# Two scan layers: fills of the scratch bank spread over the windows, the loop turned in mid-pass, copies of x and B in SBUF, and dx made on GpSimd

## The edit

One projection or transposition is put behind most windows, with the last x fill and two of the dx fills of an image moved into the image's own pass (`OWN`). A pass is cut in two at window 8 (`TURN`), and the loop body is now late half, whole pass, early half, so that it turns behind window 7 of an even image. ScalarE copies the turned B to `b_t` and x to `x_kept` in SBUF and so drains the bank; the four diagonals of B are made by VectorE from `b_t`, one each behind windows 16, 17, 18 and 20, and GpSimd makes dx from `x_kept`. The loads of the SyncE queue are put in another order. The computed values stay the same.

```diff
+OWN = ["x.2", "dx.1", "dx.2"]
+TURN = 8
...
-        3: ["norm"], 4: ["tail.0"], 5: ["tail.1"], 7: ["tail.2"], 9: ["de.0"], 10: ["de.1"], 11: ["de.2"],
-        13: ["bc"], 14: ["bt"], 17: ["x.0"], 19: ["dx.0", "x.1"], 21: ["dx.1", "x.2"], 23: ["dx.2"],
+        1: ["x.2"], 2: ["dx.1"], 3: ["norm"], 5: ["tail.0"], 6: ["dx.2"], 7: ["tail.1"], 9: ["tail.2"], 11: ["de.0"],
+        13: ["bc"], 14: ["bt"], 15: ["x.0"], 17: ["de.1"], 19: ["de.2"], 20: ["dx.0"], 21: ["x.1"],
     }
-    keep = lambda f: not first if f.startswith("tail") else not last
+    keep = lambda f: not first if f in OWN or f.startswith("tail") else not last
...
-FIRST_FILLS = ["norm", "de.0", "de.1", "de.2", "bc", "bt", "x.0", "dx.0", "x.1", "dx.1", "x.2", "dx.2"]
+FIRST_FILLS = ["norm", "de.0", "de.1", "de.2", "bc", "bt", "x.0", "x.1", "dx.0", "x.2", "dx.1", "dx.2"]
 MAIN_FILLS = flat(fill_order(False, False))
-TAILS = 3
+EARLY = len(MAIN_FILLS) - len(flat(fill_order(True, False)))
...
+        x_kept = sb("x_kept", [128, HALF])
         b_rows = sb("b_rows", [64, HALF])
+        b_t = sb("b_t", [128, 256])
...
-        def schedule(eng, prologue, main, tail):
+        def schedule(eng, prologue, early, late, tail):
+
             prologue(Batch(0, 0))
-            main(Batch(0, 0))
-            main(Batch(0, 1))
+            early(Batch(0, 0))
+            late(Batch(0, 0))
+            early(Batch(0, 1))
+            late(Batch(0, 1))
+            early(Batch(1, 0))
             last = batches // 2 - 1
             if last > 1:
                 with eng.Fori(1, last) as it:
-                    main(Batch(it, 0))
-                    main(Batch(it, 1))
-            main(Batch(last, 0))
-            main(Batch(last, 1))
+                    late(Batch(it, 0))
+                    early(Batch(it, 1))
+                    late(Batch(it, 1))
+                    early(Batch(it + 1, 0))
+            late(Batch(last, 0))
+            early(Batch(last, 1))
+            late(Batch(last, 1))
             tail(Batch(last, 1))
...
                 def load_delta(n, db):
                     sp.wait_ge(delta_made, n.count(3, db + 1))
+                    if db == 2 and not n.first:
+                        sp.sem_inc(delta_seen, 1)
+                        sp.wait_ge(decay_made, n.count(TILES_S, 0))
+                        sp.sem_inc(rep_free, 1)
                     for g in range(2):
...
                     load_c(n, 1)
+                    load_delta(n, 2)
+
+                def early(n):
                     load_c(n, 2)
-                    load_delta(n, 2)
-
-                def main(n):
-                    m = after(n)
                     load_c(n, 3)
                     if n.first:
                         load_residual(n)
+                    else:
+                        load_delta(n, 2)
+
+                def late(n):
+                    m = after(n)
+                    if not n.first:
+                        store(before(n))
                     if not is_last(n) and not is_last(m):
                         sp.wait_ge(xn_made, m.count(1, 1))
                         load(after(m))
                     if not n.first:
-                        store(before(n))
                         sp.wait_ge(out_stored, n.count(96, 0))
                         load_residual(n)
                     if not is_last(n):
+                        store_c(m)
                         load_delta(m, 0)
+                        sp.wait_ge(c_stored, m.count(32, 32))
+                        sp.sem_inc(c_store_seen, 1)
+                        load_c(m, 0)
                         sp.wait_ge(decay_made, n.count(TILES_S, 16))
                         sp.sem_inc(rep_free, 1)
                         load_delta(m, 1)
...
-                        store_c(m)
-                        sp.wait_ge(c_stored, m.count(32, 32))
-                        sp.sem_inc(c_store_seen, 1)
-                        load_c(m, 0)
                         load_c(m, 1)
-                        sp.wait_ge(decay_made, m.count(TILES_S, 0))
-                        sp.sem_inc(rep_free, 1)
-                        load_delta(m, 2)
-                        load_c(m, 2)
...
                     if w == 0:
-                        await_drained(pe, fill(n, "bt"))
+                        pe.wait_ge(diag_made, n.count(1, 1))
...
                 def turn_dx(n, db):
-                    await_drained(pe, fill(n, f"x.{db}"))
+                    pe.wait_ge(dx_made, n.count(3, db + 1))
...
-                    if db == 0 and not n.first:
-                        act.wait_ge(rep_loaded[2], n.count(64, 0))
...
+                def take_b(n):
+                    f = fill(n, "bt")
+                    await_fill(act, f)
+                    nc.scalar.activation(b_t[:, :], scratch[:, 0:256], ACT.Copy).then_inc(drained, 1)
+
+                def take_x(n, db):
 
                     f = fill(n, f"x.{db}")
                     await_fill(act, f)
                     nc.scalar.activation(in_order(y_sb[:, n.s, db, :]), by_lane(scratch[:, :]), ACT.Copy,
-                                         scale=d_skip[:, db:db + 1]).then_inc(skip_made, 1)
+                                         scale=d_skip[:, db:db + 1])
+                    if not (n.first and db == 0):
+                        act.wait_ge(dx_made, n.count(3, db))
+                    nc.scalar.activation(x_kept[:, :], scratch[:, :], ACT.Copy).then_inc(drained, 1)
...
-                def main(n):
+                def step(n, s):
                     last = is_last(n)
-                    for s in range(S_STEPS):
-                        if s < S_STEPS - 1:
-                            exps(n, s + 1)
-                        elif not last:
-                            exps(after(n), 0)
-                        if s == 1 and not last:
-                            square_mean(after(n))
-                        take_slot(n, 2 * s)
-                        if s == 2 and not last:
-                            normalise(after(n))
-                        take_slot(n, 2 * s + 1)
+                    if s < S_STEPS - 1:
+                        exps(n, s + 1)
+                    elif not last:
+                        exps(after(n), 0)
+                    if s == 1 and not last:
+                        square_mean(after(n))
+                    if s:
+                        take_slot(n, 2 * s - 1)
+                    take_slot(n, 2 * s)
+                    if s == 3 and not last:
+                        normalise(after(n))
...
-                def make_dx(n, db):
-                    dve.wait_ge(delta_made, n.count(3, db + 1))
-                    dve.wait_ge(skip_made, n.count(3, db + 1))
-                    view = lambda t: t.rearrange("p (k m) -> p k m", k=4)
-                    d = delta[:, db, :].rearrange("p (a k j) -> p k a j", a=4, k=4, j=32)
-                    made = nc.vector.tensor_tensor(dx[:, db, :].rearrange("p (k a j) -> p k a j", k=4, a=4, j=32),
-                                                   scratch[:, :].rearrange("p (k a j) -> p k a j", k=4, a=4, j=32), d, ALU.mult)
-                    made.then_inc(drained, 1)
-
                 def diagonals(n, npq):
 
                     if npq == 0:
-                        await_fill(dve, fill(n, "bt"))
-                    b = scratch[:, 0:256].rearrange("p (c m) -> p c m", c=16)[:, :, 2 * npq:2 * npq + 2]
+                        await_drained(dve, fill(n, "bt"))
+                    b = b_t[:, :].rearrange("p (c m) -> p c m", c=16)[:, :, 2 * npq:2 * npq + 2]
                     b = b[:, :, None, :].to_broadcast([128, 16, 32, 2])
                     m = lane[:, :].rearrange("p (j i) -> p j i", i=2)[:, None, :, :].to_broadcast([128, 16, 32, 2])
                     made = nc.vector.tensor_tensor(b_diag[:, n.s, npq].rearrange("p c a (j i) -> p (c a) j i", i=2), b, m, ALU.mult)
                     if npq == 3:
-                        made.then_inc(drained, 1)
+                        made.then_inc(diag_made, 1)
...
-                def main(n):
+
+                def window(n, w):
                     last = is_last(n)
-                    for w in range(S_WINDOWS):
-                        s, win = divmod(w, 2)
-                        scan(n, s, win, 0)
-                        scan(n, s, win, 1)
-                        if w == 3 and not n.first:
-                            keep_y(before(n), 2)
-                        if w in (11, 19):
-                            keep_y(n, w // 8 - 1)
-                        if not last:
-                            if w < 2:
-                                channel_stats(after(n), w)
-                            if w == 2:
-                                channel_moments(after(n))
-                            if w in (14, 15):
-                                diagonals(after(n), 2 * w - 28)
-                                diagonals(after(n), 2 * w - 27)
-                            if w in (18, 20, 22):
```

(160 more changed lines are left out.)

## The computation

```python
seq = x.reshape(B, C, L).transpose(0, 2, 1)          # L = 1024
proj = seq @ W_proj.T + b_proj
x_in = proj[..., :DIM]                               # DIM = 192
delta = proj[..., DIM:2 * DIM]
Bm = proj[..., 2 * DIM:2 * DIM + D_STATE]            # D_STATE = 16
Cm = proj[..., 2 * DIM + D_STATE:]
A = -jnp.exp(A_log)
delta = jax.nn.softplus(delta + dt_bias)
def step(h, inp):
    d_t, x_t, b_t, c_t = inp
    h = jnp.exp(d_t[..., None] * A) * h + (d_t * x_t)[..., None] * b_t[:, None, :]
    y_t = jnp.einsum('bdn,bn->bd', h, c_t)
    return (h, y_t)
y = scan(step) + x_in * D
out = y @ W_out.T + b_out
```

## The kernel as it stood

| what | value |
|---|---|
| time, median of 3 runs | 4756.67 us (4753.31 to 4763.92) |
| profiled execution | 4753.69 us, span 4751.9 us |
| TensorE matmuls, share of the span | 4043.7 us, 85% |
| VectorE | 3205.1 us, 67% |
| GpSimd | 2281.0 us, 48% |
| ScalarE | 2045.8 us, 43% |
| granted TensorE clock, mean | 0.904 |

### Its profile

How to read it: one execution, slowest core, us unless ns; L and a number is a source line. 1 busy time by engine, 2 the same in 40 slices (tenths; PEclk the granted TensorE clock), 3 DMA queues, 4 the chain that set the end, 5 groups by cost and what they waited for, 6 DMA issues and landing times. The chain is left out here.

```text
span 4751.9 us, 165090 instructions
## 1 busy us (share of the span) xinstructions
PE 4043.7 (85%) x71984; PEld 2477.6 (52%) x71984; DVE 3205.1 (67%) x3591; ACT 2045.8 (43%) x2645; POOL 2281.0 (48%) x781
## 2 busy tenths in 40 slices
PE   5994899999999848988988888885888888988988
PEld 5993666666666624444444444442444444444444
DVE  6554767575767527777777777763776777777776
ACT  2322343444344424544544544533444544544453
POOL 1111121212121105766766767772666766766776
PEclk9997999999999967988988998995998988988998
DMA  9524233333333223434444443324343343334332
GB/s 101 80 41 108 86 95 91 90 96 91 95 90 96 70 57 87 96 91 97 97 94 93 99 99 93 88 55 93 81 112 79 94 100 83 96 77 111 81 85 62
DMA packets 371301, 419.43 MB, mean 88 GB/s; under 512 B 31818, under 2 KB 284494, under 8 KB 370562
## 3 DMA queue, kind: packets, MB, share of 16 engines
q1 hardware_dynamic: 370596, 408.83, 36.9%
HBM read 267.23 MB, written 91.16 MB: 75 GB/s over the span
## 5 line engine op out<-in xcount | busy, mean ns | idle before, releaser
L1105 POOL TENSOR_TENSOR l_h<-l_h,l_c_rep 128x2048 f32<-128x2048 f32 x384 | 1740.6, 4534 | 633.5 <-DVE l_h L1016 632.9
L748 PEld LDWEIGHTS l_u_ps<-l_b_diag,l_dx_t 32*64 32x64 f32 x49152 | 863.7, 143 | 797.6 <-issue 794.1
L748 PE MATMUL l_u_ps<-l_b_diag,l_dx_t 32*64 32x64 f32 x49152 | 974.1, 231 | 261.1 <-DVE l_h L1016 149.7
L1016 DVE TENSOR_TENSOR_SCAN l_h<-l_decay,l_u_ps 128x512 f32<-128x512 f32 x768 | 891.5, 1201 | 404.7 <-PE l_y_ps L761 268.5
L1016 DVE TENSOR_TENSOR_SCAN l_h<-l_decay,l_h,l_u_ps 128x512 f32<-128x512 f32 x768 | 934.1, 1257 | 49.3 <-PE l_u_ps L748 47.6
L877 ACT ACTIVATE l_decay<-l_delta_rep,l_a_neg 128x1024 f32<-128x1024 f32 x768 | 843.2, 1139 | 203.7 <-DVE l_h L1016 201.3
L761 PE MATMUL l_y_ps<-l_h,l_state_sum 128*64 128x512 f32 x3072 | 868.7, 693 | 11.4 <-POOL l_h L1105 11.4
L1614 ACT ACTIVATE l_probs<-l_work 128x532 f32<-128x532 f32 (+1 forms) x384 | 217.7, 567 | 560.4 <-PE l_work L1468 553.7
L761 PEld LDWEIGHTS l_y_ps<-l_h,l_state_sum 128*64 128x64 f32 x3072 | 207.6, 152 | 314.3 <-issue 269.4
L1783 DVE RECIPROCAL l_den<-l_den 96x1024 f32<-96x1024 f32 x32 | 209.6, 6549 | 197.6 <-ACT l_den L1627 197.6
L1499 PE MATMUL l_acc<-l_probs,l_v 128*32 128x176 f32 (+3 forms) x3072 | 293.3, 276 | 24.5 <-ACT l_probs L1614 20.1
(11 more groups left out here) (160 smaller groups left out, 5511.5 us busy)
## 6 DMA issues: line engine op xcount, KB each, us to landing
l_c_rep<-l_c_by_state SPq DMA_DIRECT2D x256, 512.0 KB, 6.5
l_delta_rep<-l_delta SPq DMA_DIRECT2D x384, 128.0 KB, 5.5
l_x<-x_after_l SPq DMA_DIRECT2D x48, 768.0 KB, 5.4
l_qk_parts<-l_qk SPq DMA_DIRECT2D x48, 768.0 KB, 4.7
l_x_res<-x_after_l SPq DMA_DIRECT2D x192, 128.0 KB, 3.0
l_x<-x SPq DMA_DIRECT2D x64, 192.0 KB, 8.9
x_after_l<-l_x SPq DMA_DIRECT2D x64, 192.0 KB, 4.1
l_x_res<-x_after_l SPq DMA_DIRECT2D x16, 768.0 KB, 5.4
```

The source lines that it names most:

```text
L748: made = nc.tensor.matmul(u_ps[64 * par:64 * par + 64, w % U_RING, r - 2 * win, at:at + 64], dx_t[rows, n.s, db, k, 64 * g:64 * g + 64], b ...
L1016: nc.vector.tensor_tensor_scan(h[:, s % S_RING, npi, t], decay[:, 2 * (s % 2) + npi, t], u, start, ALU.mult, ALU.add).then_inc(scanned, 1)
L1105: nc.gpsimd.tensor_tensor(view, view, c_rep[:, 2 * q:2 * q + 2, :], ALU.mult).then_inc(c_applied, 1)
```

## Forecast, written ahead of the run

TensorE, the most loaded engine, was taken to bound the scan layers at 92 us a pass. The diagonal stage and fill waits together save 7.4 us a pass, 237 us in 32 passes, giving 4525 us, range 4430 to 4670.

## Measured

The kernel now needs 3.7% less time.

The changed kernel takes 4582.36 us (median of 4 runs, 4575.11 to 4598.03) against 4760.3 us for the kernel before in the same session (4 runs): a ratio of 0.9628, 95% interval 0.9593 to 0.9663, 178 us less. The profiled execution is the slowest of the four, 4598.03 us, span 4596.2 us.

What follows compares the result with a forecast made beforehand.

Steps and rivals of the forecast that it cites:

- The stage of the B diagonals loses 6 us a pass, and most of it goes: Scan layers: TensorE loses about 6 us in this 11 us stage; spread projections, early B copy and separate windows recover most.
- The waits between dx and x fills, 1.4 us a pass, go: Scan layers: TensorE waits 13.7 us in ten passes for ScalarE between these fills; one fill in most windows removes it.
- The turn only moves and gives nothing: Loop turn, 56.7 us at five turns, then half clock: it only moves to window 8, counted as neither gain nor loss.
- What the change adds stays far from TensorE's load: GpSimd takes three multiplications a pass at some idle time, ScalarE four short copies; neither comes near TensorE's load.
- VectorE would shed work: In each pass, VectorE sheds three multiplications, which GpSimd takes over.
- its uncounted gains and the waits that come back as equal: Less waiting at a pass's start, and the part of 237 us returning as other waits, taken as nearly equal.
- The strongest way to the other side: Scratch bank: copies and GpSimd's dx make TensorE wait 3 us for each of three fills; about 4800 us; slower 0.05.

## Review

### Why the prediction was right about the gain, and which term was mis-sized

**Where the gain comes from.** The changed kernel is 178 us faster (4760.3 to 4582.36). The main cause is the respaced fills of the scratch bank together with diagonals of B that are spread over four windows. With the diagonals spread and B copied to SBUF in the kernel before, and nothing else, the time was 4760.69 us: 0 us gained. With the new order of fills and loads and the new turn beside them, dx still on VectorE, it was 4605.75 us: 155 us of the 178. With all of the change but the diagonals bunched again in one step it was 4770.68 us: all of it lost. So spreading alone gives nothing, and the new fills give nothing when diagonals that read SBUF are bunched. What the new fills would give with bunched diagonals of 1.2 us each, and what the new order of the SyncE loads is worth by itself, no run shows. The move of dx to GpSimd adds 23 us (4605.75 to 4582.36), or 34 us by the ratios to the kernel before that was run beside each: 0.97 (0.9667 to 0.9733) against 0.9628 (0.9593 to 0.9663).

**The stage of the B diagonals loses 6 us a pass, and most of it goes: right in where the gain lies, too large in its size, and too simple in what brings it.** VectorE's waits for decays, 109.2 us over both layers, are gone. TensorE's waits for scans fell from 149.7 to 80.7 us, and its busy time by 24 us at a clock of 0.91 in place of 0.88: together 93 us of the 192 that 6 us a pass make, which is half and not most; the diagonals' growth, below, stands in the same stage. And spreading is not sufficient. In the kernel before with spread diagonals alone the waits for scans fell further, to 53.2 us, but the waits for dx grew from 10.1 to 90.2 us, because dx queued on VectorE behind a late diagonal, and the waits for decays stayed at 107.1 us. With the fills respaced as well, dx still on VectorE, the decays cost 0.2 us and dx 16.7 us.

**The waits between dx and x fills, 1.4 us a pass, go: right.** They were 44.0 us over both layers, and 2.8 us of waits for the copy of a turned dx are left.

**The turn only moves and gives nothing: not refuted, but not settled.** With the turn put back between two images the kernel took 4600.1 us, 18 us more, with overlapping intervals (0.9643 to 0.9729 against 0.9593 to 0.9663). TensorE's waits with nothing released were 135.4 us with the turn put back, and 105.3 us with it in mid-pass. What makes these waits is open; some stand in straight code, where no loop turns (one of 4.2 us in the changed kernel, in the first pass of a layer).

**What the change adds stays far from TensorE's load: this is the step that failed.** The prediction had no term for the diagonals, so it let them cost what they did before, 1213 ns each, and wrote that VectorE would shed work. Read from SBUF, a diagonal takes 2461 ns on average, 314.6 us in all against 149.7, because one that starts inside a GpSimd instruction waits until that is nearly over. The growth is 5.2 us of VectorE a pass (165 us over 32 passes), more than the 2.1 us that the three multiplications for dx gave back (0.69 us each). Part of it came from that very move: with dx left on VectorE the diagonals took 270.4 us. In the stretch of the diagonals VectorE is then busy for 26.64 of 26.8 us. This was on the path. With two of the four diagonals left out from the fourth image on, 100 us of VectorE's work, the time was 4514.01 us, 68 us less. With each diagonal made from one input, 66 us less of VectorE's time (3294.0 to 3227.7 us busy), it was 4516.26 us, also 66 us less. The predicted 4525 us was 57 us too low. VectorE's busy time in the two layers rose by 91 us (2131.2 to 2222.0); at 0.68 us of time for each, as with the two diagonals left out, that is 62 us, an estimate, and so about the size of what is missing. No run had diagonals of 1213 ns in the new order, so the 57 us are not shown to be this alone. The prediction also took its uncounted gains and the waits that come back as equal, which no run separates; that the forecast came this near is in part luck. The measured time lay in the range, 4430 to 4670 us.

**The strongest way to the other side**, three fills a pass each held for 3 us by the copies and by GpSimd's dx, did not come: TensorE's waits for the copy of x are 5.1 us in four cases and 2.5 us in two over both layers, none over 1.3 us.

### What to carry to other kernels

When one shared buffer and one in-order queue serve several stages, spreading one stage can just move the wait to the next consumer in the queue, as it did here (96 us less of one wait, 80 us more of another, the time the same): respace producer slots and queue together, and test each half alone. Copying a PSUM operand to SBUF to free its bank is not free for the reader: if that engine then reads both tensors from SBUF beside a busy GpSimd, price it with GpSimd's long instruction ahead of it. Placing it where GpSimd is idle, or just ahead of GpSimd's instruction, is the obvious next step, which no run here tried. Work that is added to a less loaded engine counts where it stands, not by the engine's mean: VectorE was busy for 72% of the span and for 99% of the stage that mattered.

### What the runs showed of the hardware that was not expected

- A 128x1024 fp32 multiplication on VectorE with one input in PSUM took 1196 to 1225 ns in 128 cases, also beside GpSimd's product; with both in SBUF it took 1190 to 3782 ns. Four in a row in the prologue, with GpSimd idle, took 1218 to 1226 ns. In the changed kernel all 90 that started inside a GpSimd instruction ended 1.08 to 1.09 us after it. GpSimd pays as well: its product went from 4.53 to about 5.44 us behind a diagonal that had started first, and its sum of 128x512 from 1282 to a median of 2247 ns.
- The same write with one input and a constant took 661 ns at best, and still up to 3260 ns beside GpSimd, 1938 ns on average.
- With the diagonals bunched, the 64 u matmuls behind a wait of 5.79 us took 1.99 us instead of 1.16, at a granted clock of 0.50, the lower of its two levels (1.2 of 2.4 GHz). In the changed kernel those behind the wait of 2.28 us at the turn in mid-pass took 1.99 us at 0.50 too, and the sum over the states behind them 3.68 us instead of 1.94.
- TensorE's waits with nothing released grew from 105.3 to 141.2 us when VectorE's work was cut by leaving out two diagonals: part of what one fix frees comes back there.
